# Chunks of the score rows: 4, 4, 4 tiles and one of 96 keys with the latents, media groups of 2, 3, 3, 3 and 2 tiles

**Trace summary.** One profiled execution on the slowest core, in us unless ns is written; L12 is line 12 of the kernel. 1 busy time (PEld: TensorE's weight loads), 2 busy tenths in 40 slices (PEclk: granted clock), 3 DMA queues, 4 the chain that ended last, 5 costly groups with the idle time before them and its releaser, 6 DMA issues. The chain is left out here.

```text
span 1133.1 us, 23087 instructions
## 1 busy us (share of the span) xinstructions
PE 1067.7 (94%) x8948; PEld 732.9 (65%) x8948; DVE 794.4 (70%) x1631; ACT 543.4 (48%) x691; POOL 412.5 (36%) x737
## 2 busy tenths in 40 slices
PE   5999999999999999999999998699999899989998
PEld 3455866857858758668577575444466666756765
DVE  6946958959869689599597642766887637287282
ACT  4623535525445355364354422433577637377362
POOL 6541744735827637457366220000211111111110
PEclk9999999999999999999999998899999899998999
DMA  7451363454453544534534232124777636186141
GB/s 248 128 186 38 104 199 91 127 176 115 134 165 107 162 145 118 198 96 127 182 109 141 72 113 116 71 75 149 306 267 283 241 133 224 75 292 234 72 151 39
DMA packets 75595, 170.35 MB, mean 150 GB/s; under 512 B 20630, under 2 KB 41110, under 8 KB 66262
## 3 DMA queue, kind: packets, MB, share of 16 engines
q1 hardware_dynamic: 43248, 113.77, 28.8%
q0 software_dynamic: 18672, 28.62, 9.5%
q10 hardware_dynamic: 13558, 26.34, 6.7%
HBM read 110.98 MB, written 1.05 MB: 99 GB/s over the span
## 5 line engine op out<-in xcount | busy, mean ns | idle before, releaser
L750 PE MATMUL p_u<-probs_t,media_slots 128*128 128x256 f16 (+1 forms) x832 | 225.8, 271 | 10.7 <-DMA probs_t<-probs_turned 10.7
L752 PE MATMUL p_u<-probs_t,media_slots 128*128 128x256 f16 (+1 forms) x832 | 226.3, 272 | 0.0
L751 PE MATMUL p_u<-probs_t,media_slots 128*128 128x256 f16 (+1 forms) x832 | 225.8, 271 | 0.0
L1216 DVE SCALAR_TENSOR_TENSOR weights_split<-w_f,weights_split 128x512 f16<-128x512 f32 x288 | 178.6, 688 | 24.6 <-ACT weights_split L1113 24.1
L750 PE MATMUL p_sim<-media_cols,q_keyspace 128*128 128x384 f16 (+1 forms) x512 | 173.5, 339 | 0.8 <-DMA media_cols<-probs 0.8
L751 PE MATMUL p_sim<-media_cols,q_keyspace 128*128 128x384 f16 (+1 forms) x512 | 173.5, 339 | 0.0
L752 PE MATMUL p_sim<-media_cols,q_keyspace 128*128 128x384 f16 (+1 forms) x512 | 172.0, 336 | 0.0
L1113 ACT ACTIVATE weights_split<-w_f 128x2048 f16<-128x2048 f32 x72 | 135.1, 1899 | 20.1 <-DMA w_f<-w 11.2
L207 POOL DMA_DIRECT2D media_cols<-probs x256 | 125.7, 499 | 43.4 <-DVE probs L548 38.5
L562 DVE CUSTOM_DVE_ANT_0 probs<-p_sim,mask_bias 128x384 f32<-128x384 f32 (+1 forms) x128 | 72.4, 586 | 88.3 <-PE p_sim L752 86.9
L325 ACT ACTIVATE media_slots<-media_slots,residual 128x512 f16<-128x512 f32 x104 | 88.9, 874 | 91.8 <-DVE media_slots L511 91.6
(11 more groups left out here) (261 smaller groups left out, 2302.8 us busy)
## 6 DMA issues: line engine op xcount, KB each, us to landing
w_f<-w SPq DMA_DIRECT2D x72, 1024.0 KB, 5.2
media_slots<-ctx ACTq DMA_DIRECT2D x12, 1536.0 KB, 7.1
media_cols<-probs SPq DMA_DIRECT2D x192, 48.0 KB, 2.1
media_cols<-probs POOLq DMA_DIRECT2D x192, 48.0 KB, 1.9
probs_t<-residual SPq DMA_DIRECT2D x128, 56.0 KB, 2.4
probs_t<-residual POOLq DMA_DIRECT2D x128, 56.0 KB, 2.1
probs_t<-probs_turned SPq DMA_DIRECT2D x128, 56.0 KB, 2.4
probs_t<-probs_turned POOLq DMA_DIRECT2D x128, 56.0 KB, 2.1
```

What stands on the lines that cost most here:

```text
L750: pe.matmul(out_, lhs[0], rhs[0], start=first, stop=False)
L751: pe.matmul(out_, lhs[0], rhs[1], start=False, stop=False)
L752: return pe.matmul(out_, lhs[1], rhs[0], start=False, stop=last)
L1216: last = dve.scalar_tensor_tensor(lo[:, t, :], wst[k][j % 2][:, t, :], WEIGHT_SCALE, hi[:, t, :], ALU.mult, ALU.subtract)
```

**Timings so far.**

| | before |
|---|---|
| median of three runs | 1134.83 us |
| profiled execution, its own time | 1135.25 us |
| span of the profile | 1133.1 us |
| TensorE (PE) busy | 1067.7 us, 94% |
| VectorE (DVE) busy | 794.4 us, 70% |
| ScalarE (ACT) busy | 543.4 us, 48% |
| GpSimd (POOL) busy | 412.5 us, 36% |
| granted TensorE clock, 335 to 632 us | 1.00 |
| PE waits for `media_cols` transfers, 0 to 760 us | one, 0.8 us, at the first batch |
| PE waits for `probs_t` transfers, 0 to 760 us | nine, 10.7 us |

**Reference program.**

```
# x: (8, 64, 512), ctx: (8, 1601, 512), mask: (8, 1601), 8 heads of 64
ctx = layernorm(ctx); lat = layernorm(x)
kv  = concat(ctx, lat * kv_gate)            # 1601 + 64 keys
q, k, v = lat @ Wq, kv @ Wk, kv @ Wv
sim = q*SCALE . k ; sim = where(valid, sim - rowmax, -1e30)
attn = softmax(sim)                         # per batch: 8*64 rows x 1665 keys
x = x + (attn @ v) @ Wout
x = x + self_attention(layernorm(x))
x = x + moe(layernorm(x))                   # shared expert + top 2 of 8
```

**Change tried.** The chunks of key tiles were 4, 3, 3, 3 (the last with the latents); they become 4, 4, 4 and the last tile alone, of which only three of the four blocks of 32 keys are computed (65 keys need three), with the latents. A row of `probs` is so 1632 + 64 instead of 1664 + 64 values, and the gap in the packed row is zeroed once. The groups in which tiles are sent change from 1, 3, 3, 3, 3 to 2, 3, 3, 3, 2 tiles. The two waits that guard the turn buffers move by a tile, and chunk 2 now waits for the last two groups, where before chunk 2 waited for the fourth and chunk 3 for the fifth.

```diff
--- before.py
+++ after.py
@@ -39,13 +39,15 @@
     FULL = F // P
     REM = F - FULL * P
     MT = FULL + 1
-    KP = MT * P
+    LAST = (REM + Q - 1) // Q
+    KP = FULL * P + LAST * Q
     KEYS = KP + NQ
     KT = MT + 1
 
     NC = 4
-    TILES = [range(0, 4), range(4, 7), range(7, 10), range(10, 13)]
-    GROUPS = [range(0, 1), range(1, 4), range(4, 7), range(7, 10), range(10, 13)]
+    TILES = [range(0, 4), range(4, 8), range(8, 12), range(12, 13)]
+    GROUPS = [range(0, 2), range(2, 5), range(5, 8), range(8, 11), range(11, 13)]
+    NEED = [(0, 1), (2,), (3, 4), ()]
     NSLOT = 2 * MT + 2
     HALF = 6
     PARTS = [range(0, 5), range(5, 13)]
@@ -137,6 +139,13 @@
         gw_f = slots[:, 26, 0:DT * E].rearrange("p (t e) -> p t e", t=DT)
 
         ctx_rows = ctx_in.rearrange("b f d -> (b f) d")
+
+
+        def twice(a):
+            return a.rearrange("p (o q) -> p o q", o=2)
+
+        def both(a):
+            return a.rearrange("p (o q) -> p o q", o=1).broadcast_to((P, 2, NQ))
 
         def row_slot(b, k):
             return (MT * b + k + 2) % NSLOT
@@ -275,6 +284,7 @@
                                pattern=[[0, 1]], channel_multiplier=-1).then_inc(s_id, 1)
             pool.affine_select(out=head_of[:, 1:2], in_=head_of[:, 1:2], compare_op=ALU.is_gt, fill=0.0, base=1 - NQ,
                                pattern=[[0, 1]], channel_multiplier=1).then_inc(s_id, 1)
+            pool.memset(pack[:, KP:MT * P], 0.0)
             pool.memset(mask_u8[:], 1).then_inc(s_zero, 1)
             pool.wait_ge(s_id, 6)
 
@@ -365,8 +375,8 @@
                 if t == 0:
                     act.wait_ge(s_xt[2], TURN * (b + 1))
                     act.wait_ge(s_xu[2], TURN * (b + 1))
-                copy(pack16[:, 0:KEYS, 1], probs[:, t % 2, :], rinv[:, t:t + 1])
-                copy(pack16[:, KEYS:KEYS + NQ, 1], probs[:, t % 2, KP:KEYS], rinv[:, t:t + 1]).then_inc(s_ph, 1)
+                copy(pack16[:, 0:KP, 1], probs[:, t % 2, 0:KP], rinv[:, t:t + 1])
+                copy(twice(pack16[:, MT * P:KT * P, 1]), both(probs[:, t % 2, KP:KEYS]), rinv[:, t:t + 1]).then_inc(s_ph, 1)
 
             def u_hi(b, p, h):
                 n = 2 * (2 * b + p) + h
@@ -538,13 +548,13 @@
 
             def turn_media(b, k):
                 g = MT * b + k
-                gr = (k + 2) // 3
+                gr = (k + 1) // 3
                 dve.wait_ge(s_xl, g + 1)
                 if k == 0 and b > 0:
                     dve.wait_ge(s_ph, NT * b)
-                if k in (7, 10):
-                    dve.wait_ge(s_xt[0 if k == 7 else 1], TURN * (b + 1))
-                    dve.wait_ge(s_xu[0 if k == 7 else 1], TURN * (b + 1))
+                if k in (8, 11):
+                    dve.wait_ge(s_xt[0 if k == 8 else 1], TURN * (b + 1))
+                    dve.wait_ge(s_xu[0 if k == 8 else 1], TURN * (b + 1))
                 dve.transpose(turned(gr)[:, :, k - GROUPS[gr][0]].rearrange("p c t j -> p t c j"), slots[:, split_slot(b, k), :]).then_inc(s_tx, 1)
 
             def q_lo(b, dt):
@@ -578,12 +588,14 @@
 
             def probs_lo(b, t):
                 dve.wait_ge(s_ph, NT * b + t + 1)
-                split_lo(pack16[:, 0:KEYS, 0], probs[:, t % 2, :], pack16[:, 0:KEYS, 1], rinv[:, t:t + 1])
-                split_lo(pack16[:, KEYS:KEYS + NQ, 0], probs[:, t % 2, KP:KEYS], pack16[:, KEYS:KEYS + NQ, 1], rinv[:, t:t + 1]).then_inc(s_pl, 1)
+                split_lo(pack16[:, 0:KP, 0], probs[:, t % 2, 0:KP], pack16[:, 0:KP, 1], rinv[:, t:t + 1])
+                split_lo(twice(pack16[:, MT * P:KT * P, 0]), both(probs[:, t % 2, KP:KEYS]), twice(pack16[:, MT * P:KT * P, 1]), rinv[:, t:t + 1]).then_inc(s_pl, 1)
 
             def turn_probs(b, t):
                 n = NT * b + t
                 dve.wait_ge(s_pl, n + 1)
+                if n == 0:
+                    dve.wait_ge(s_zero, 1)
                 if n > 1:
                     dve.wait_ge(s_pt[(t - 2) % NT], TURN * (b + 1 if t > 1 else b))
                     dve.wait_ge(s_pu[(t - 2) % NT], TURN * (b + 1 if t > 1 else b))
@@ -770,18 +782,18 @@
                 else:
                     if c == 0:
                         pe.wait_ge(s_ql, DT * (b + 1))
-                        pe.wait_ge(s_xt[0], TURN * (b + 1))
-                        pe.wait_ge(s_xu[0], TURN * (b + 1))
-                    pe.wait_ge(s_xt[c + 1], TURN * (b + 1))
-                    pe.wait_ge(s_xu[c + 1], TURN * (b + 1))
+                    for g in NEED[c]:
+                        pe.wait_ge(s_xt[g], TURN * (b + 1))
+                        pe.wait_ge(s_xu[g], TURN * (b + 1))
                     if b == 0 and c == NC - 1:
                         pe.wait_ge(s_lpl, 2 * NT + 1)
 
                 ks = TILES[c]
-                n = len(ks) * P
+                blocks = range(0, LAST if c == NC - 1 else NB)
+                n = len(ks) * len(blocks) * Q
                 for dt in range(DT):
                     last = product(psim[c][:, 0:n], [qp[:, h, dt, t * P:(t + 1) * P] for h in range(2)],
-                                   [xT16[:, :, ks[0]:ks[-1] + 1, dt, :, 1 - h].rearrange("p a k j -> p k a j") for h in range(2)],
+                                   [xT16[:, blocks[0]:blocks[-1] + 1, ks[0]:ks[-1] + 1, dt, :, 1 - h].rearrange("p a k j -> p k a j") for h in range(2)],
                                    dt == 0, dt == DT - 1)
                 if c == NC - 1:
                     last = product(psim[c][:, n:n + NQ], [q[:, t, :] for q in qnow[b % 2]],
```

**Predicted.** TensorE was taken to bound the eight batches: about 5.5 us saved in the row tiles, nearly all eaten by an estimated 5 us of new waits for media columns, gave 1134.8 us, no change, with a range from 1130 to 1139.5 us.

**Effect.** About level: a run takes 0.32% more time than it did.

The changed kernel takes 1.0032 times the time of before, 95% interval 1.0017 to 1.0048: about 3.6 us slower by the ratio, and 3.0 us by the medians (1137.89 us of 22 runs against 1134.85 us of 22 runs of before). Timed again beside the experiments the ratio was 1.0034 (1.0015 to 1.0053). The profiled execution took 1136.14 us.

The account below looks back on a forecast made before the run.

Parts of the forecast that it names:

- That TensorE bounds the batches: Eight batches: TensorE's matmuls run gapless at full clock, others have idle time; shorter scores and new TensorE waits count in full.
- The gain: Score matmuls of each row tile: 8.62 us falls to about 8.45 us, 0.17 us less for 32 tiles, about 5.5 us.
- VectorE's maximum: VectorE's last chunk shrinks, so it hands on its maximum some 0.2 us sooner, mostly off the path.
- The waits: TensorE at chunk 2: last media columns needed earlier, up to 1.1 us at other boundaries, an estimated 5 us in all.
- the one boundary that was worked out: Boundary shown: last transfer lands near 315.0, chunk 2 starts about 314.2; 2 us slack becomes a wait of about 0.7 us.
- The first batch: First batch, where TensorE already waited 0.8 us for the last group's columns: about 1 us of wait.
- The queue slips a full tile in every batch, so that each waits some 1.3 us: Transfer queue in every batch: one of two ways to a slower end, 1139.5 us.
- No change: Whole kernel: 1134.8 us predicted, waits eating nearly the whole gain; chance of staying within 0.2% 0.42.

**Why the prediction was wrong.**

The main cause of the measured outcome: in the first row tile of each batch TensorE waits, over all eight batches, 12.7 us for the last group of media columns where it waited 0.8 us, because that group is needed a chunk earlier and is also sent later. This is more than the 7.0 us that the shorter score chunks save. With the groups of before put back and the new chunks kept, the waits fell to 2.2 us and the kernel took 0.9952 times the time of before instead of 1.0032 times.

- **That TensorE bounds the batches, and that both shorter scores and new waits count in full: right in the main.** Its matmuls didn't quite follow each other "without gaps at the full clock", as the prediction had it: before the change it waited nine times for the probabilities, 10.7 us in all, and its granted clock was 0.96 from 56 to 152 us. But when the first row tile read the columns of other keys, already there, so that it waited for none, the kernel took 1128.50 us against 1139.54 us for the change timed beside it. Of the 11.0 us, 12.7 us of waits less 3.1 to 3.6 us that came back as waits for the probabilities give 9.1 to 9.6 us, and a granted clock of 0.9817 against 0.9796 goes with the rest.

- **The gain, forecast as 0.17 us for a row tile and 5.5 us in all: right in kind, too small.** A row tile fell from 8.62 to 8.40 us, so 0.22 us and 7.0 us in all. The 96 columns run at 43 ns as forecast; the 512 columns take 217 ns and not 218, and rounding of that size, 36 times in each of 32 row tiles, is 1.2 us. The Trainium skill ("TensorE: Matmul & The Clock Gate", section "Back-to-back issue gap") gives N / 2.4 + 2.5 ns as the gap of a single, isolated matmul at the full clock, from which one estimates 215.8 ns for 512 columns and 42.5 ns for 96: the series of this trace run at that, with 217 and 43 ns. The same section puts a stream of weight load and matmul with 512 columns at about 131 ns; here each matmul has its load and takes 217 ns, and the measurement decides.

- **VectorE's maximum, forecast 0.2 us sooner and "mostly off the path": it was on the path.** TensorE's waits for the probabilities fell by 1.8 us in all, at the start of `attend` in most batches from between 0.63 and 0.68 us to between 0.39 and 0.50 us, and a wait for VectorE by 0.2 us. With the old chunks and only the groups changed they stayed at 0.65 to 0.70 us. This term, put at nearly nothing, gave back 2.0 us.

- **The waits, forecast as up to 1.1 us at each later boundary, about 1 us in the first batch and 5 us in all: this is the step that failed.** The mechanism and the place were right, and at the one boundary that was worked out, where the fourth batch begins, the forecast 0.7 us (0.8 us by its own times, 315.0 against 314.2) was measured as 0.59 us. The size was off at the others: the seven later boundaries wait 9.1 us together (1.93, 1.62, 0.59, 1.27, 1.26, 1.29 and 1.12 us), 1.3 us on average.

  The boundary worked out had 2.0 us to spare before the change and was the roomiest of the seven. At the other six SyncE's issues ended 5.3 to 6.3 us after the batch's first score matmul instead of 5.21 us, which, with the landing 1.5 us behind, leaves 0.9 to 1.8 us to spare. At the boundary worked out SyncE had no issue left for 0.57 us before the fourth group of tiles, which went when its last tile was turned. At five of the other six the issues ran back to back, with gaps of 0.04 to 0.14 us ahead of that group, so they ended later. At six of the seven, slack, earlier need (1.33 us) and measured shift of the issues give the wait within 0.1 us. In the third batch they give 0.6 us and 1.62 us were waited: TensorE went on 2.5 us behind the last issue, not 1.5 us, in both profiles of the change, and why is open.

- **The first batch was the largest single error: about 1 us forecast, 2.8 us added.** There TensorE already waited 0.8 us, so there was no slack, and every part of the shift counts in full. The first needed use of the last group came 1.33 us earlier (one chunk of 12 x 164 ns earlier, after a chunk that is 0.64 us longer), and the last landing moved from 63.6 to 65.1 us. So 0.8 + 1.3 + 1.5 us = 3.6 us, as measured.

- **"The queue slips a full tile in every batch, so that each waits some 1.3 us", given as the way to a slower end: the waits came out so, the slip only in part.** Against the batch's first score matmul, SyncE's last issues end 0.8 to 1.6 us later than before the change (1.15 us on average), where VectorE takes 1.44 us for a tile. Nor is it mainly the fourth group that waits for its tile, as the prediction had it: at the back-to-back boundaries the whole series starts later, by 0.90 us in the fifth batch, as its first group has two tiles. With the groups of before the issues end 5.22 us after the first score matmul of the fourth batch, and 6.46 us after it with those of the change.

- **Neither part alone costs what both cost.** The new chunks alone add 1.4 us of listed waits (2.2 us, time 0.9952); the new groups alone add 2.3 us (3.1 us, time 1.0038); both together add 11.9 us (time 1.0032). Against 0.9 to 2.0 us to spare at a boundary, the earlier need takes 1.3 us and the later sending 0.8 to 1.6 us: each alone nearly fits, and the sum doesn't.

- **"No change" was therefore the wrong side of a close sum.** 7.0 us of gain against 11.9 us of waits, with 2.0 us given back at other waits, makes 2.9 us slower, and 3.6 us were measured (1.9 to 5.5 us by the interval).

**What to carry to other kernels.**

When a change moves both the moment at which data is needed and the moment at which it is sent, add both shifts before comparing them with the slack, and read the slack at each repetition of the stage, the tightest and the first above all. Where the consumer already waits there is none, and where the queue issues back to back it is the start of the series that counts, not the tile that the last group waits for. A tiling that saves work on the bounding engine can keep the old order of transfers: here the new chunks with the old groups were 5.5 us faster than before, while the groups, which look like a matching detail, turned the gain into a loss.

**What the runs showed of the hardware.**

- SyncE took 0.63 us for each issue of a transfer of 48 KB or less in a back-to-back series (10.02 us for 16), against 0.49 us on GpSimd (7.81 us for 16). TensorE went on 1.5 us behind the end of SyncE's last issue in seven of the eight batches (1.49 to 1.57 us) and 2.5 us behind it in one. A last group of two tiles instead of three didn't shorten the series: SyncE's last 16 issues took 10.02 us with it and 10.20 us before. Whether the transfers ahead slow an issue was not tested.
- Matmuls of 96 columns kept 43 ns and those of 64 columns about 27 ns, with a weight load before every one.
- Two profiles of almost the same work differed by about 3 us through the time at 1.2 GHz (granted clock 0.96 against 0.98 in one window of 96 us). Differences of that size can't be read from one pair of spans.
- The same wait wasn't always followed by the same clock. After TensorE's wait of 3.1 to 3.3 us at the start of the last batch's `attend` the granted clock fell to 1.2 GHz in five of the six profiles, and stayed at 1.00 in one of the changed kernel.
